# An unread product in each step of a recurrence, and its function table loaded once

## The diff under test

TensorE issues one more product in each step, behind the two of the step: a float16 product of 128 rows, 128 output channels and 384 columns. Its operands are one tile of ones, and it writes PSUM bank 7, which nothing reads. The results of the steps now go round four banks, not eight. ScalarE loads the table set with the sigmoid by an instruction ahead of its loop. One memset fills the new tile, and TensorE waits for it at the start.

```diff
+IDLE = 384
...
-        t = alloc(nc, ctx, "rn", dict(yx=([P, NCH, B], F32), up=([P, NH, HB], F32)))
+        t = alloc(nc, ctx, "rn", dict(yx=([P, NCH, B], F32), up=([P, NH, HB], F32), idle=([P, IDLE], F16)))
...
             @block.tensor
             def _(pe):
-                pe.wait_ge(s.zero, 1)
+                def keep_clock():
+
+                    pe.matmul(ps[:, 7, 0:IDLE], t.idle[:, 0:P], t.idle[:, :], start=True, stop=True)
+
+                pe.wait_ge(s.zero, 2)
                 with pe.Fori(0, LOOPS) as it:
                     for n in range(NCH):
                         if n % NH == 0:
                             pe.wait_ge(s.x, it * NB + n // NH + 1)
                         pe.wait_ge(s.y, ONE + it * NCH + n)
                         for k in range(0, C, Q):
-                            mm = pe.matmul(ps[k:k + Q, n % 8, 0:B], f.vw[:, k:k + Q], t.yx[:, n, :], start=True, stop=True)
+                            mm = pe.matmul(ps[k:k + Q, n % 4, 0:B], f.vw[:, k:k + Q], t.yx[:, n, :], start=True, stop=True)
                         mm.then_inc(s.pre, 1)
+                        keep_clock()
 
             @block.scalar
             def _(act):
+                act.preload_act_table_set("sigmoid_and_others")
                 act.sem_inc(s.y, ONE)
...
-                        act.activation(t.yx[0:C, (n + 1) % NCH, :], ps[0:C, n % 8, 0:B], ACT.Sigmoid).then_inc(s.y, 1)
+                        act.activation(t.yx[0:C, (n + 1) % NCH, :], ps[0:C, n % 4, 0:B], ACT.Sigmoid).then_inc(s.y, 1)
...
                 dve.memset(t.yx[0:C, 0, :], 0.0).then_inc(s.zero, 1)
+                dve.memset(t.idle[:, :], 1.0).then_inc(s.zero, 1)
```

## What the kernel has to compute

```python
Wx = jnp.einsum('bti,hi->bth', x, W)            # B, T, H = 32, 1024, 64
Wx = batch_norm(Wx)                             # mean and variance over B*T
Vt = V.T
def step(yt, wx_t):
    yt = jax.nn.sigmoid(wx_t + yt @ Vt)
    return (yt, yt)
_, ys = jax.lax.scan(step, y0, jnp.swapaxes(Wx, 0, 1))
# the output is x + ys
```

## Baseline

| quantity | value |
| --- | --- |
| time, median of 3 runs | 5601.82 us (5592.0 to 5602.02) |
| span of the profiled execution | 5601.3 us |
| mean granted TensorE clock over the span | 0.842 of full |
| busy: TensorE, VectorE, ScalarE | 4174.5, 2885.4, 2052.4 us |
| recurrence: first product, end of span | 4940.8 us, 5601.3 us |
| recurrence: steps, products, table loads | 1024, 4096 records of matmul, 16 |

### Its profile

One profiled execution on the slowest core, in us unless ns is written; L12 is line 12 of the kernel. 1 busy time (PEld: TensorE's weight loads), 2 busy tenths in 40 slices (PEclk: granted clock), 3 DMA queues, 4 the chain that ended last, 5 costly groups with the idle time before them and its releaser, 6 DMA issues. The chain is left out here.

```text
span 5601.3 us, 119229 instructions
## 1 busy us (share of the span) xinstructions
PE 4174.5 (75%) x49534; PEld 2268.9 (41%) x49534; DVE 2885.4 (52%) x3622; ACT 2052.4 (37%) x3728; POOL 311.3 (6%) x281
## 2 busy tenths in 40 slices
PE   1779877887888778878887655448999999755554
PEld 0334433343334334433433224445666666323232
DVE  5554556455545554555455274227777777521111
ACT  0443344334433443344344240004444444333332
POOL 1001000100010001000100120000000000000000
PEclk9889989998899899889999875559999999965555
DMA  6000000000000000000000230000000000000000
GB/s 116 7 13 9 5 13 9 12 5 13 9 12 5 13 9 12 5 13 9 5 12 9 46 81 3 4 4 8 11 7 7 7 7 11 1 0 15 15 15 15
DMA packets 48929, 80.58 MB, mean 14 GB/s; under 512 B 25275, under 2 KB 33603, under 8 KB 48547
## 3 DMA queue, kind: packets, MB, share of 16 engines
q1 hardware_dynamic: 44899, 63.58, 5.4%
q0 software_dynamic: 3648, 10.90, 0.9%
HBM read 49.09 MB, written 25.37 MB: 13 GB/s over the span
## 5 line engine op out<-in xcount | busy, mean ns | idle before, releaser
L448 PE MATMUL ps<-conv_hi,cw_glu_hi 128*128 128x512 f16 x2048 | 790.3, 386 | 68.7 <-DVE conv_lo L642 68.7
L449 PE MATMUL ps<-conv_lo,cw_glu_hi 128*128 128x512 f16 x2048 | 790.5, 386 | 0.0
L450 PE MATMUL ps<-conv_hi,cw_glu_lo 128*128 128x512 f16 x2048 | 788.1, 385 | 0.0
L537 ACT ACTIVATE conv_th<-ps,cw_bglu 128x512 f32<-128x512 f32 x256 | 175.9, 687 | 1071.3 <-PE ps L450 1071.3
L1644 PE MATMUL ps<-rn_yx,fw_vw 128*32 128x32 f32 x4096 | 331.4, 252 | 315.7 <-ACT rn_yx L1655 313.5
L628 DVE STREAM_TRANSPOSE conv_zw<-conv_zs 128x2048 f32<-128x2048 f32 x128 | 473.2, 3697 | 149.3 <-ACT conv_zs L504 149.3
L651 DVE TENSOR_SCALAR conv_th<-conv_th 128x512 f32<-128x512 f32 x256 | 109.3, 427 | 781.2 <-ACT conv_th L537 780.8
L429 PE MATMUL ps<-conv_zw,cw_toep 64*32 64x64 f32 x16384 | 361.7, 258 | 180.0 <-issue 139.8
L504 ACT ACTIVATE conv_zs<-ps,cw_bwin 128x512 f32<-128x512 f32 x512 | 330.1, 685 | 346.5 <-DVE conv_zw L632 246.2
L429 PEld LDWEIGHTS ps<-conv_zw,cw_toep 64*32 64x32 f32 x16384 | 329.3, 135 | 253.9 <-issue 253.7
L411 PE MATMUL ps<-conv_u,cw_win_hi 128*32 128x512 f16 x2048 | 229.5, 437 | 225.4 <-ACT conv_zs L504 204.2
(11 more groups left out here) (332 smaller groups left out, 6656.1 us busy)
## 6 DMA issues: line engine op xcount, KB each, us to landing
conv_xio<-in_x_dram SPq DMA_DIRECT2D x32, 512.0 KB, 5.4
prep_xall<-in_x_dram SPq DMA_DIRECT2D x8, 1024.0 KB, 29.4
conv_tokens<-conv_xio POOLq DMA_DIRECT2D x16, 512.0 KB, 4.4
aw_x<-conv_tokens SPq DMA_DIRECT2D x8, 1024.0 KB, 22.8
attn_residual<-tn_res SPq DMA_DIRECT2D x32, 256.0 KB, 3.0
at_tin<-attn_residual SPq DMA_DIRECT2D x32, 256.0 KB, 3.7
out_dram<-aw_x SPq DMA_DIRECT2D x8, 1024.0 KB, 9.1
prep_rows<-kernel_rows SPq DMA_DIRECT2D x16, 256.0 KB, 6.7
```

The source lines that it names most:

```text
L448: pe.matmul(o, w.glu_hi[:, k, col], t.hi[:, k, tok], start=(k == 0), stop=False)
L449: pe.matmul(o, w.glu_hi[:, k, col], t.lo[:, k, tok], start=False, stop=False)
L450: mm = pe.matmul(o, w.glu_lo[:, k, col], t.hi[:, k, tok], start=False, stop=(k == CH - 1))
```

## Forecast, written ahead of the run

The prediction took the chain of products, sigmoid and handover to bound the recurrence. Savings of 107 us from the clock and 16 us from the table load, 123 us in all, gave 5478 us, range 5445 to 5540 us.

## Timing with the edit

| | before | after |
| --- | --- | --- |
| median | 5596.91 us (5587.86 to 5602.02, 4 runs) | 5653.89 us (5648.37 to 5657.54, 4 runs) |
| span of the profiled execution | 5601.3 us | 5646.8 us |
| first product of the recurrence to the end of the span | 660.5 us | 718.4 us |
| granted clock in the recurrence | 0.50 | 0.50 |

The kernel became 1% slower: ratio 1.01, 95% interval 1.0086 to 1.0114. The forecast was 5478 us, with a range of 5445 to 5540 us.

The account below looks back on a forecast made before the run.

Parts of the forecast that it names:

- the chain of product, sigmoid and handover: Recurrence, last 660 us: 0.35 us of products, 0.20 us of sigmoid and 0.06 us of handover make a step of 0.61 us.
- the high clock would be granted within the first few steps: Recurrence: with the unread product TensorE is busy for most of the step, so 2.4 GHz replaces 1.2 GHz.
- the high clock would be kept, once there: Recurrence: 2.4 GHz, once granted, stays; a clock up for only part of the time falls in the range's upper part.
- the product fits beside the sigmoid at the low clock too: Each step: 384 columns stream in 0.32 us at 1.2 GHz, with some 0.5 us until the next step, off the chain.
- strongest way to the other side: Unread product's weight load or drain delays the next step 0.15 us at a low clock: 5735 us; chance of slower 0.05.
- What the clock gives: Each step's products: 0.07 us off the last, 0.035 us off the spacing of four; 0.105 us a step, 107 us over 1024.
- What the table load gives: Recurrence loop turns: the 1.28 us load delays the next sigmoid by about 1.1 us; 15 of them give 16 us.

## Review

### Why the prediction was wrong

The main cause of the measured slowdown: TensorE was never granted more than 0.50 of the full clock in the recurrence, and at 0.50 the unread product of 384 columns is too wide for the gap. It made TensorE the bound of every step, 0.687 us for 0.613 us, which is 75 us over 1024 steps; the table load ahead of the loop gave 17.5 us back. Without the unread product the kernel took 5587 us; with it 5654 us; with it and 32 more of the same ahead of the loop, which bring the clock up, 5525 us. That last time lies inside the forecast range of 5445 to 5540 us: what carried the kernel out of the range is the clock that did not rise by itself.

The forecast had taken the high clock from an earlier stage of the kernel before, with PE busy 77 us in 100 at a mean granted clock of 0.95. In finer slices of that stage (stretch, length, busy us of PE, PEld, DVE, ACT, POOL, granted clock, DMA share, GB/s) one sees how the clock rose there:

```profile
4815.00:4820.00 5.00, 3.71 (x8) 1.86 (x9) 1.16 (x7) 0.00 (x0) 0.00 (x0) 0.50 0.00 0
4820.00:4825.00 5.00, 5.00 (x10) 2.16 (x9) 2.44 (x2) 1.06 (x1) 0.00 (x0) 0.71 0.00 0
4840.00:4845.00 5.00, 3.63 (x9) 1.44 (x8) 3.55 (x4) 1.38 (x2) 0.00 (x0) 1.00 0.00 0
```

The clock had fallen to 0.50 around a pause of TensorE of about 7 us. It came back within an unbroken row of large products, eight records of 512 columns from 4817.19 on, 6.54 us long, and then stayed at 1.00 with PE busy only 3.6 us in 5.

- **That the chain of product, sigmoid and handover bounds the recurrence: right.** It was 0.61 us in each step of the kernel before, and with the unread product taken out the step was 0.61 us again.
- **That the high clock would be granted within the first few steps: wrong, and this decided the result.** The forecast compared busy time: 77 us in 100 at a clock of 0.95 in an earlier stage, 51 in 100 at 0.50 here, so a TensorE busy for most of the step should get the high clock. After the change PE was busy 100 us in 100 at 0.50. Busy time is the time that records cover, and records overlap: in the row of 32 products of 384 columns they were 0.527 us long and started 0.32 us apart at 0.50, and were 0.326 us long and started 0.163 us apart at 1.00. So a share of 100 in 100 doesn't say how closely products follow each other: in the step 0.43 us lay between the start of the unread product and that of the next, not 0.32 us. And in the stage at 0.95 the busy share goes with a clock that was being kept; it doesn't tell what brings a low one up, as the slices above show. Two unread products of 512 columns in a step brought 1.00 in the fourth step (one run), and one of 512 or of 384 stayed at 0.50 to the end. Which property of the work decides, its share of the time or the length of its unbroken stretches, stays open. Constant data played no part at this width: with values of the normalized input in place of the ones the kernel took 5655 us (one run), again at 0.50.
- **That the high clock would be kept, once there: right, but untested by the change itself.** With 32 more unread products back to back ahead of the loop, the same loop ran at 1.00 for all of its 1024 steps. Reaching the level took more than keeping it. Whether the steps would keep it without an unread product in them was not measured.
- **That the product fits beside the sigmoid at the low clock too: wrong by the start and by 0.11 us beside the columns.** The forecast let it begin 0.1 us into the step and gave it 0.5 us. In the trace it begins 0.25 us behind the first of the step's own four records, and the next step's products start 0.43 us later; 0.25 + 0.43 us is more than the 0.61 us of the chain. Of the 0.43 us, 0.32 us are the 384 columns, an estimate from products of this width back to back ahead of the loop: at 0.50 they started 0.32 us apart. (The forecast's estimates were 0.32 us and, at the high clock, 0.16 us; 0.163 us was measured at 1.00.) The other 0.11 us were there at both levels (0.54 us for 1024 columns at 1.00, of which 0.43 us are columns by the 0.163 us for 384). That is about as long as the record of the unread product's own weight load, 0.10 us, but no run shows that the weight load is the reason. With 256 columns the product did fit, and the kernel took 5584 us; with 512 a step took 0.11 us more than with 384, and the kernel 5773 us (one run each). So the forecast's strongest way to the other side, a hold-up of the next step at a low clock, is what happened, with 0.074 us a step and not the 0.15 us it named. (From its own terms, 5602 - 16 + 1024 x 0.15, it would come to 5739 us and not to 5735.) The forecast left 0.09 in all for a kernel that is not faster. That was far too little, since the gain rested on a rise of the clock in steps of this kind, and no row showed a case of it.
- **What the clock gives: right in kind, half again too large.** It was put at 0.105 us a step, 107 us in all, from convolution products of 64 columns that fell from 310 to 217 ns. Behind the row of 32 products, at a clock of 1.00, the step was 0.545 us, 0.07 us less, about 70 us in all. The last record was to lose 0.07 us and lost 0.046, from 252 to 206 ns; the spacing of the four was to lose 0.035 us and lost about 0.02.
- **What the table load gives: right.** 16 us were forecast; the two traces show 15 turns of 1.17 us, 17.5 us, and the kernel with the early load and the four banks but without the unread product was 0.22 to 0.44% faster than before, 12 to 25 us.

### What to carry to other kernels

A filler product (one whose result nothing reads) is bought at the low clock: work out whether it fits the gap at the clock that is granted now (0.50 here), from when it can start, its columns (0.32 us for 384 here) and the time beside them (0.11 us here), before counting what a clock of 1.00 would give. Try an unbroken row of products ahead of the loop to bring the clock up: here the same 384 columns in each step made the kernel 1% slower without that row and 1.3% faster with it. Whether the row alone would do, with no filler in the steps, is the next thing to measure. Don't read the share of busy time as the thing that the clock answers to; look at the granted clock in the first steps.

### What the runs showed of the hardware

- The granted clock depended on what came before, not only on what ran: one and the same loop stood at 0.50 for 718 us and, behind 32 back-to-back products of 384 columns, at 1.00 for all of its steps.
- A TensorE that the profile calls busy in 100 us of 100 stayed at a clock of 0.50 for over 600 us, with one unread product of 256, of 384 or of 512 columns in each step.
- A small float32 product of 128x32 gained little from a granted clock of 1.00 in place of 0.50: 252 ns to 206 ns for a record, and 0.25 to 0.18 us from the first of a step's four records to the start of the next product.
- Between the float32 products of two steps, float16 products of 128 rows and 128 output channels took about 0.11 us more than such products back to back, at either clock: 0.43 us for 384 columns at 0.50, where back to back they started 0.32 us apart, and 0.54 us for 1024 columns at 1.00, where 0.163 us for 384 back to back gives 0.43 us. Whether the 0.11 us lie ahead of the columns or behind them is not shown.
